# Product-keys stage: head pairs added on GpSimd before they are turned, sums handled in pieces of 512, 20 candidate pairs

**Trace summary.** The page is one execution under the profiler, slowest core; times in us unless marked ns, Lnnn a source line. Parts: engine busy times, 40 slices in busy tenths (PEclk is TensorE's granted clock), DMA queues, the critical chain, the costliest instruction groups (busy, mean ns, idle before and its releaser), DMA issues. The chain is left out here.

```text
span 2431.9 us, 32168 instructions
## 1 busy us (share of the span) xinstructions
PE 1975.5 (81%) x10146; PEld 1279.4 (53%) x10146; DVE 1662.4 (68%) x3948; ACT 1070.7 (44%) x2364; POOL 536.1 (22%) x610
## 2 busy tenths in 40 slices
PE   8999799856699983324999999999867997985797
PEld 5666544334477762213676766766645444444444
DVE  4555378856223226885999989988843789997666
ACT  3333355433243431003665666656411665664343
POOL 1222044422000001211000000000000477776111
PEclk9999899966799995666999999999976999997878
DMA  2000000031000002100000000000050112221100
GB/s 79 26 26 17 26 18 18 18 112 43 35 27 26 17 4 86 35 9 26 1 6 14 1 6 14 6 5 1 5 188 1 31 57 63 65 64 56 53 30 26
DMA packets 39096, 81.45 MB, mean 33 GB/s; under 512 B 9030, under 2 KB 20623, under 8 KB 38215
## 3 DMA queue, kind: packets, MB, share of 16 engines
q1 hardware_dynamic: 30790, 63.25, 7.6%
q0 software_dynamic: 8192, 16.79, 2.4%
HBM read 63.24 MB, written 16.78 MB: 33 GB/s over the span
## 5 line engine op out<-in xcount | busy, mean ns | idle before, releaser
L1866 ACT ACTIVATE pk_sums<-pk_sum 128x512 f32<-128x512 f32 x448 | 243.3, 596 | 226.8 <-PE pk_sum L2092 215.7
L1968 DVE SCALAR_TENSOR_TENSOR pk_level<-pk_sums,pk_least 128x1024 f32<-128x1024 f32 x256 | 324.0, 1276 | 22.2 <-ACT pk_sums L1866 21.0
L2099 PE MATMUL pk_weights<-product_keys_early_ident,pk_level 128*128 128x128 f32 x2048 | 267.3, 273 | 35.9 <-DVE pk_level L1968 35.9
L2309 POOL DMA_INDIRECT tk_values<-top_keys_values,tk_index x256 | 243.8, 952 | 197.7 <-DVE tk_index L2475 121.1
L2099 PEld LDWEIGHTS pk_weights<-product_keys_early_ident,pk_level 128*128 128x128 f32 x2048 | 231.9, 141 | 102.1 <-issue 66.6
L2624 PE MATMUL tk_to_act<-tk_keys,tk_xT 128*128 128x512 f32 x512 | 236.0, 613 | 32.6 <-ACT tk_scores L2375 31.9
L2624 PEld LDWEIGHTS tk_to_act<-tk_keys,tk_xT 128*128 128x128 f32 x512 | 97.6, 196 | 153.3 <-issue 97.4
L2091 PE MATMUL pk_sum<-pk_lay_rows,pk_partsT 96*128 96x512 bf16 x448 | 170.0, 379 | 0.2 <-ACT pk_sums L1866 0.2
L2092 PE MATMUL pk_sum<-pk_lay_columns,pk_partsT 96*128 96x512 bf16 x448 | 169.2, 378 | 0.0
L1381 PEld LDWEIGHTS moe_outs<-experts_early_w,moe_hT 128*128 128x128 f32 x1024 | 133.5, 192 | 59.7 <-issue 59.6
L1316 DVE SCALAR_TENSOR_TENSOR moe_r<-moe_outs,moe_gates,moe_r 128x128 f32<-128x128 f32 x128 | 36.0, 344 | 172.0 <-PE moe_outs L1381 172.0
(11 more groups left out here) (398 smaller groups left out, 3835.2 us busy)
## 6 DMA issues: line engine op xcount, KB each, us to landing
moe_x<-x_after_attention SPq DMA_DIRECT2D x8, 512.0 KB, 3.6
tk_scores<-top_keys_compress SPq DMA_DIRECT2D x1, 4096.0 KB, 15.2
tk_values<-top_keys_values,tk_index POOLq DMA_INDIRECT x256, 2.5
att_x_proj<-x_first SPq DMA_DIRECT2D x4, 512.0 KB, 5.2
att_x_res<-x_first SPq DMA_DIRECT2D x4, 512.0 KB, 4.2
x_after_attention<-att_y SPq DMA_DIRECT2D x4, 512.0 KB, 4.8
x_after_experts<-moe_y SPq DMA_DIRECT2D x8, 256.0 KB, 2.0
lin_x<-x_after_experts SPq DMA_DIRECT2D x4, 512.0 KB, 4.5
```

What stands on the lines that cost most here:

```text
L1866: act.activation(sums[:, n % SUMS, half * HALF:(half + 1) * HALF], bank[:], ACT.Copy).then_inc(S.free.sem, 1)
L1968: dve.scalar_tensor_tensor(level[:, n % LEVELS, :], sums[:, n % SUMS, :], least[:, t % 2, h:h + 1], sums[:, n % SUMS, :], ALU.is_ge, ALU.m ...
L2099: ins = pe.matmul(weights[:, ch * P:(ch + 1) * P], level[:, n % LEVELS, ch * P:(ch + 1) * P], ident[:], is_transpose=True, start=h == 0 an ...
L2309: pool.indirect_dma_start(out=values[:, slot, k, :], out_offset=None, in_=c["values"], in_offset=bass.IndirectOffsetOnAxis(ap=index[slot][ ...
```

**Timings so far.**

| | before |
|---|---|
| time, median of 3 runs | 2431.93 us (2420.52 to 2434.08) |
| time of the profiled execution | 2433.73 us |
| its span in the profile | 2431.9 us |
| busy in the span: PE, DVE, ACT, POOL | 1975.5, 1662.4, 1070.7, 536.1 us |
| granted TensorE clock, mean | 0.887 |
| first and last of the 32 `weigh` operations start at | 1172.9 us and 1775.2 us |
| granted clock in 1500 to 1600 us | 1.00 |

**Computes.**

```python
# H = 8 heads, NKEYS = 32 keys a side, K = 8, keys (H, NKEYS, 2, 128), expert_down and expert_up (1024, 128)
xn = _rmsnorm(x, norm_w)
q = (xn @ w_q.T).reshape(b, t, H, 2, DK)
sim1 = jnp.einsum('bthd,hkd->bthk', q[..., 0, :], keys[:, :, 0, :])
sim2 = jnp.einsum('bthd,hkd->bthk', q[..., 1, :], keys[:, :, 1, :])
s1, i1 = jax.lax.top_k(sim1, K)
s2, i2 = jax.lax.top_k(sim2, K)
all_idx = (i1[..., :, None] * NKEYS + i2[..., None, :]).reshape(b, t, H, K * K)
all_sc = (s1[..., :, None] + s2[..., None, :]).reshape(b, t, H, K * K)
fs, pk = jax.lax.top_k(all_sc, K)
fi = jnp.take_along_axis(all_idx, pk, axis=-1)
wd = expert_down[fi]
wu = expert_up[fi]
hidden = jax.nn.gelu(jnp.einsum('btd,bthkd->bthk', xn, wd), approximate=False)
hidden = hidden * jax.nn.relu(fs)
out = jnp.einsum('bthk,bthkd->btd', hidden, wu)
# and around it: x = _layernorm(x + out)
```

**Change tried.**

- GpSimd adds the kept sums of two heads (`merge`), and TensorE turns the total of the pair: four times eight blocks a tile instead of eight times eight.
- All eight heads' sums are built on TensorE; `shift` is gone. ScalarE copies each piece of 512, and DVE's threshold works on pieces of 512: it compares the piece in its PSUM bank and multiplies the copy in SBUF. There are four banks instead of three, and a bank is free for the next build when DVE's threshold has read it, where it was when ScalarE had copied it. The SBUF copies have room for three heads instead of four.
- The two subtractions that split the similarities (`rest_of`, `low_of`) are done on GpSimd instead of DVE, on all eight heads instead of seven.
- The best eight are looked for among 20 candidate pairs instead of 64: four small sums instead of one.
- The result of the up projection goes through a bank shared with other work and a copy of ScalarE to SBUF (`take_up`), for each tile. `weigh` of the tile before comes behind head 2 instead of head 0.

```diff
...
-    PER_FILL = len(ON_TENSOR)
-    SPLIT = slice(2 * ON_TENSOR[0], 2 * ON_TENSOR[-1] + 2)
-    BUILT = [(t, h) for t in range(ALL) for h in ON_TENSOR]
+    COMBOS = 2 * HEADS
+    PER_FILL = COMBOS // 2
+    UNITS = ALL * HEADS
     AHEAD = 2
-    SUMS = 4
-    LEVELS = 4
+    PAIRS = HEADS // 2
+    KEPT_PAIRS = 3
+    CANDIDATES = sum(TOP // (rank + 1) for rank in range(TOP))
+    SUMS = 3
     KEPT = 4
...
-        sum_banks = [m.psum(f"sum{i}", [P, HALF]) for i in range(3)]
+        sum_banks = [m.psum(f"sum{i}", [P, HALF]) for i in range(2 * AHEAD)]
         weights = m.psum("weights", [P, CHUNKS * P])
-        to_dve = m.psum("to_dve", [P, HALF])
...
+            def rest_of(t):
+                pool.wait_ge(A.free.sem, taken_from_A("sims", t, 0))
+                pool.tensor_tensor(rest[:], sims[:, t % KEPT].rearrange("p h s k -> p (h s) k"),
+                                   parts[:, :, 0, :], ALU.subtract).then_inc(rest_ready, 1)
+            def low_of(t):
+                pool.wait_ge(middle_ready, t + 1)
+                pool.tensor_tensor(parts[:, :, 2, :], rest[:], parts[:, :, 1, :], ALU.subtract).then_inc(low_ready, 1)
+            def merge(q):
+                own = level[:, q % KEPT_PAIRS]
+                pool.wait_ge(level_ready, 4 * (q + 1))
+                pool.tensor_tensor(own[:, 0, :], own[:, 0, :], own[:, 1, :], ALU.add).then_inc(merged, 1)
             norm(0)
-            for b in range(B):
-                if b > 0:
-                    rsqrt(b * HALVES - 1)
-                if b + 1 < B:
+            for t in range(2):
+                rest_of(t)
+                low_of(t)
+            for t in range(ALL):
+                b, at = divmod(t, TILES)
+                chained = t + 2 < ALL
+                if chained:
+                    rest_of(t + 2)
+                merge(t * PAIRS)
+                if chained:
+                    low_of(t + 2)
+                merge(t * PAIRS + 1)
+                if at == 2 and b + 1 < B:
                     norm(b + 1)
-                rsqrt(b * HALVES)
+                merge(t * PAIRS + 2)
+                if t > 0 and t % PER_HALF == 0:
+                    rsqrt(t // PER_HALF - 1)
+                merge(t * PAIRS + 3)
...
-            def take_sum(unit):
-                if unit is None:
+            def take_sum(n):
+                if n >= UNITS:
                     return
-                t, h = unit
-                n = t * HEADS + h
-                after(act, level_ready, n - SUMS + 1)
                 for half in range(2):
-                    act.wait_ge(S.full.sem, S.to_take(0))
-                    bank = S.take()
-                    act.activation(sums[:, n % SUMS, half * HALF:(half + 1) * HALF], bank[:], ACT.Copy).then_inc(S.free.sem, 1)
+                    u = 2 * n + half
+                    act.wait_ge(sum_full, u + 1)
+                    after(act, level_ready, u + 1 - 2 * SUMS)
+                    act.activation(sums[:, n % SUMS, half * HALF:(half + 1) * HALF], sum_banks[u % len(sum_banks)][:],
+                                   ACT.Copy).then_inc(sum_ready, 1)
+            def take_up(t):
+                g, i = divmod(t, PER_HALF)
+                act.wait_ge(A.full.sem, A.to_take(0))
+                if i == 0:
+                    after(act, r_ready, g - 1)
+                bank = A.take()
+                act.activation(added_up[:, g % 2, i, :], bank[:, 0:P], ACT.Copy).then_inc(A.free.sem, 1)
...
             def pairs_of(t):
                 steps.settle()
                 steps.do(dve.tensor_reduce(largest[:], tops[:].rearrange("p h s k -> p h (s k)"), AX.X, ALU.max,
                                            apply_absolute_value=True))
-                steps.do(dve.tensor_tensor(pairs[:], spread(tops[:, :, 0, :], 3, TOP),
-                                           spread(tops[:, :, 1, :], 2, TOP), ALU.add))
+                at = 0
+                for rank, rows in ((0, 1), (1, 1), (2, 2), (4, 4)):
+                    columns = TOP // (rank + rows)
+                    own = pairs[:, :, at:at + rows * columns].rearrange("p h (a b) -> p h a b", b=columns)
+                    steps.do(dve.tensor_tensor(own, spread(tops[:, :, 0, rank:rank + rows], 3, columns),
+                                               spread(tops[:, :, 1, 0:columns], 2, rows), ALU.add))
+                    at += rows * columns
...
-            def shift(t, h):
-                steps.link(dve.tensor_tensor(sums[:, (t * HEADS + h) % SUMS, :].rearrange("p (i j) -> p i j", j=KEYS),
-                                             spread(sims[:, t % KEPT, h, 0, :], 2, KEYS),
-                                             spread(sims[:, t % KEPT, h, 1, :], 1, KEYS), ALU.add))
             def keep(t, h):
                 n = t * HEADS + h
-                if h in ON_TENSOR:
-                    dve.wait_ge(S.free.sem, taken_from_S(BUILT.index((t, h))))
-                after(dve, summed, n - LEVELS + 1)
-                dve.scalar_tensor_tensor(level[:, n % LEVELS, :], sums[:, n % SUMS, :], least[:, t % 2, h:h + 1],
-                                         sums[:, n % SUMS, :], ALU.is_ge, ALU.mult).then_inc(level_ready, 1)
+                if n % 2 == 0:
+                    after(dve, summed, n // 2 - KEPT_PAIRS + 1)
+                for half in range(2):
+                    u = 2 * n + half
+                    cols = slice(half * HALF, (half + 1) * HALF)
+                    dve.wait_ge(sum_ready, u + 1)
+                    dve.scalar_tensor_tensor(level[:, n // 2 % KEPT_PAIRS, n % 2, cols], sum_banks[u % len(sum_banks)][:],
+                                             least[:, t % 2, h:h + 1], sums[:, n % SUMS, cols],
+                                             ALU.is_ge, ALU.mult).then_inc(level_ready, 1)
             def weigh(t):
                 g, at = divmod(t, PER_HALF)
-                dve.wait_ge(summed, (t + 1) * HEADS)
+                dve.wait_ge(summed, (t + 1) * PAIRS)
...
+                dve.tensor_tensor(r[:], added_up[:, g % 2], x[:, g // HALVES % 2, half_of(g), :], ALU.add).then_inc(r_ready, 1)
...
                 b, at = divmod(t, TILES)
                 more = t + 1 < ALL
                 for h in range(HEADS):
-                    if h in on_vector:
-                        shift(t, h)
-                    if h == 0 and t > 0:
+                    keep(t, h)
+                    if h == 2 and t > 0:
                         weigh(t - 1)
-                    keep(t, h)
-                    if t + 2 < ALL:
-                        if h == 1:
-                            rest_of(t + 2)
-                        if h == 4:
-                            low_of(t + 2)
                     if more:
...
+            def build_sum(n):
+                if n >= UNITS:
                     return
-                t, h = unit
-                i = ON_TENSOR.index(h) * 2
-                pe.wait_ge(A.free.sem, taken_from_A("partsT", t, 1))
+                t, h = divmod(n, HEADS)
+                pe.wait_ge(A.free.sem, taken_from_A("partsT", t, h * 2 // PER_FILL))
                 for half in range(2):
-                    if S.must_wait(0):
-                        pe.wait_ge(S.free.sem, S.to_claim(0))
-                    bank = S.claim()
-                    pe.matmul(bank[:], partsT[:, t % 3, i, :], lay_rows[:, half * HALF:(half + 1) * HALF], start=True, stop=False)
-                    pe.matmul(bank[:], partsT[:, t % 3, i + 1, :], lay_columns[:], start=False, stop=True).then_inc(S.full.sem, 1)
-            def add_level(t, h):
-                n = t * HEADS + h
-                pe.wait_ge(level_ready, n + 1)
+                    u = 2 * n + half
+                    bank = sum_banks[u % len(sum_banks)]
+                    after(pe, level_ready, u + 1 - len(sum_banks))
+                    pe.matmul(bank[:], partsT[:, t % 3, 2 * h, :], lay_rows[:, half * HALF:(half + 1) * HALF], start=True, stop=False)
+                    pe.matmul(bank[:], partsT[:, t % 3, 2 * h + 1, :], lay_columns[:], start=False, stop=True).then_inc(sum_full, 1)
+            def add_levels(q):
+                if q < 0:
+                    return
+                t, p = divmod(q, PAIRS)
+                if p == 0:
+                    after(pe, weighed_ready, t)
+                pe.wait_ge(merged, q + 1)
                 for ch in range(CHUNKS):
-                    ins = pe.matmul(weights[:, ch * P:(ch + 1) * P], level[:, n % LEVELS, ch * P:(ch + 1) * P],
+                    ins = pe.matmul(weights[:, ch * P:(ch + 1) * P], level[:, q % KEPT_PAIRS, 0, ch * P:(ch + 1) * P],
                                     ident[:], is_transpose=True,
-                                    start=h == 0 and ch % PER_HALF == 0,
-                                    stop=h == HEADS - 1 and ch % PER_HALF == PER_HALF - 1)
+                                    start=p == 0 and ch % PER_HALF == 0,
```

(120 more changed lines are left out.)

1 line of the change is left out of this document (removed).

**Forecast.** The prediction took DVE and TensorE together to bound the product-keys stage, then DVE: 16.0 us of work plus 1.4 idle is 17.4 a tile, 2.0 saved, 64 us over 32 tiles: 2,368 us, range 2,325 to 2,420.

**Outcome.** Slower: a run takes 2.6% more time than it did.

The change makes the kernel slower: 2489.8 us (median of 8 runs, 2481.0 to 2495.0) against 2427.0 us (8 runs, 2420.5 to 2434.1), a ratio of 1.026 (95% interval 1.024 to 1.028). The profiled execution's span is 2489.3 us against 2431.9. The whole difference lies in the product-keys stage: from the first to the last weighing 654.8 us pass instead of 602.3, so a tile of tokens takes 21.1 us instead of 19.4; the first weighing also starts 5.2 us later, and as much time follows the last as before.

The account below looks back on a forecast made before the run.

Parts of the forecast that it names:

- this term: On DVE: sums with two SBUF operands lengthen beside GpSimd; hold and idle time together given 1.4 us a tile.
- the small pair sums: On DVE: the only operations still with two SBUF operands beside GpSimd; such ones never passed 0.353 us.
- The loop of banks: Matmuls, copy, next threshold: eight heads each waiting 0.7 us give 21.6 us a tile, about 2,500 us; slower at all: 0.08.
- The rest of the sum: DVE's work a tile, 17.6 to 16.0 us; TensorE no longer the limit; GpSimd about 13 us, below DVE.
- the terms that the prediction lists: DVE a tile: less 1.22 (head), 0.62 twice (subtractions), about 0.5 (candidates); thresholds 11.3 us instead of 10.1.
- TensorE's role as the limit: TensorE a tile: 32 blocks instead of 64 lose nearly 4 us, head's sums and transposes add 1.1; stops being the limit.
- the room that the prediction saw: Product-keys stage: 17.4 us a tile instead of 19.4, 2.0 saved, 64 us over 32 tiles.

**Why the prediction was wrong.**

The forecast was 2,368 us with a range of 2,325 to 2,420; the kernel took 2489.8 us against 2427.0 before and became slower, not faster.

**The main cause is GpSimd's hold on DVE's operations.** GpSimd's pair sums of 1,024 columns (2.4 us each, four a tile) hold up those DVE operations that read two SBUF operands, and the normalising: about 100 us of the changed kernel, 3.3 us a tile. With these sums cut to 8 columns (which leaves the other columns of the odd heads out of the result) the kernel took 2395.1 us, 31 us less than the kernel before, and DVE's busy time in the stage fell from 582.8 to 485.2 us; with an unused sum of 1,024 columns on scratch data put behind each of them it took 2487.9 us again. The Trainium skill, "SBUF — State Buffer", section "SBUF: two separate sides", calls the port pair that both engines use an exclusive lock, held for a whole instruction while the other fully blocks. The traces agree: the longest small sum took 2397 ns beside GpSimd sums of 2366, and 1308 ns when these were cut in two, while the small sums beside it kept their 180 ns.

**The step that failed was the size of this term.** The prediction had seen the mechanism (a sum with two SBUF operands took 1.56 us instead of 0.69 beside GpSimd) and had seen that thresholds reading PSUM escape it: they took 739 ns at the mean, never over 753. But it counted only "the small pair sums" as held, and gave the hold and all idle time together 1.4 us a tile; measured were 3.3 us of hold and 2.3 of idle time. What a held operation loses is the rest of GpSimd's instruction and not a share of its own time: in each group of pair sums one of 32 elements took 2.39 us where its neighbours took 0.18, so it lost 2.2 us, and the residual sum of 512, which starts 0.5 us into a merge, lost 1.7. The pair sums alone lost 65 us, 2.1 a tile. The prediction also left out the residual sum (which the change itself moved from a PSUM bank to a copy in SBUF), the floor and the normalising, 36 of the 100 us. And the meeting is no matter of chance, as the program makes it regular: the merge starts with the end of a pair's second threshold, the very point behind which the pair sums, the residual sum and the normalising stand.

**The loop of banks was the smaller part.** The prediction named as its strongest way to a slower kernel that a bank is free only after DVE's threshold. That loop exists: with the short merge in place, freeing banks at ScalarE's copy (the threshold then reads the copy in SBUF twice) took DVE's wait from 75 to 10 us and the kernel from 2395.1 to 2343.9 us. DVE's whole idle time in the changed kernel was 72 us, 2.3 a tile, not the 5.6 that the prediction asked of the loop to reach 2,500 us. It had been 65 us, 2.1 a tile, before the change, so the 1.4 us forecast for hold and idle time together was less than the idle time alone had been. That the time came near this rival's figure is coincidence, as it came from another cause; with the loop alone removed and the merge kept, the kernel took 2604.6 us.

**The rest of the sum was sound, with smaller slips.** DVE's own work without the hold is 15.5 us a tile (582.8 less 100.9 us, over 31 tiles) where 16.0 was forecast; the terms that the prediction lists add up to 15.8. It put GpSimd before the change at 3% busy where the row it names shows 5.66 of 100 us, which changes nothing in the sum. GpSimd's work a tile is now 12.1 us (374.35 over 31), near the forecast 13. Turning half as many blocks ended TensorE's role as the limit: it was 83% busy instead of 96%. But its busy time a tile fell only from 18.3 to 17.6 us where nearly 3 us less was forecast; in the kernel with the 8-column merge, with the same matmuls and a granted clock of 1.00 instead of 0.96, it was 16.3. For DVE a tile is then 15.5 us of work, 3.3 of hold and 2.3 of idle time: 21.1 us, as measured. With the loop out of the way and the merge cut to 8 columns the kernel took 2343.9 us, so the room that the prediction saw was there, but none of these kernels reaches it with the whole merge running: the wish to free banks early and the wish to keep thresholds off SBUF exclude each other while GpSimd sums.

**Why undoing the merge doesn't help.** With TensorE turning every head again and all else as changed, the kernel took 2482.5 us: TensorE's work is 19.5 us a tile, against 18.3 before the change, as it also builds the eighth head.

**What to carry to other kernels.**

Before moving work to GpSimd, list DVE's operations with two SBUF operands, and for each ask what GpSimd runs at that moment by program order: price each meeting at the rest of GpSimd's instruction, not at a share of the operation's own time. The operations with one SBUF tensor need a look too, as the normalising shows. Cutting GpSimd's instruction in two helped a lone DVE operation (the residual sum, 2404 to 1325 ns) and not a group of them. Moving the pair sums and the normalising away from the end of a pair's second threshold would be the next thing to try; it wasn't tried.

**What the runs showed of the hardware.**

- The hold works the other way too: GpSimd's first splitting subtraction had a mean of 1156 ns in the kernel after, 1472 with the whole merge and thresholds that read SBUF twice, and 2047 with the 8-column merge and such thresholds.
- Where an operation starts in relation to GpSimd's decides whether it is held. The first of the four pair sums starts 0.03 us behind the recorded start of the merge, reads two SBUF operands as well, and took 210 to 218 ns in all 30 groups between the first and the last weighing; the second, 0.17 us behind that start, took 2380 to 2397 ns in each of them. What happens between the two points isn't shown.
- A DVE operation is also held with only one SBUF tensor: the normalising (one 128x128 tensor, mean and root as its scalars) took 334 ns at the median and up to 2377. In every group of four the first starts 0.16 us ahead of the merge and took about 0.34 us, the second took 2.38, and the other two 0.33.
- After TensorE had stood idle for 3.1 us waiting for a bank (to 1515.7 us in the kernel after), its granted clock fell to 0.54 between 1518 and 1521 us, close to the lower level of 1.2 GHz, and bf16 matmuls of 512 columns went from 0.38 to 0.63 us. Over the stage the mean granted clock is 0.96 against 1.00 before.
